# Graph aggregation in three passes over rounded halves, in a kernel of normalisation, graph convolution and mixture of experts

## The diff under test

The copy of the transposed adj out of PSUM becomes adjT_hi, rounded to float32r; VectorE makes adjT_lo from the bank and adjT_hi. GpSimd makes xn_hi and xn_lo from xn. The four products of a group become four times three passes. The aggregation now waits for the split of xn and for both low halves of adjT. In the main loop VectorE makes them just before and just after `weigh(i, 7)`; GpSimd makes its halves after `residual(i.at(1))`.

```diff
@@ -125,8 +125,11 @@
         rs1 = sb("rs1", [P, T])
         nb1 = sb("nb1", [P, T])
         xn = sb("xn", [P, 2, T, D])
+        xn_hi = sb("xn_hi", [P, T, D], F32R)
+        xn_lo = sb("xn_lo", [P, T, D], F32R)
         xb = sb("xb", [P, T, D])
-        adjT = sb("adjT", [P, GG, NC, N])
+        adjT_hi = sb("adjT_hi", [P, GG, NC, N], F32R)
+        adjT_lo = sb("adjT_lo", [P, GG, NC, N], F32R)
 
         aT_hi = sb("aT_hi", [P, TOK], F32R)
         aT_lo = sb("aT_lo", [P, TOK], F32R)
@@ -159,6 +162,7 @@
         yT = sb("yT", [P, TOK])
         o_sb = sb("o_sb", [P, T, D])
         wait_cell = sb("wait_cell", [P, 2])
+        pool_cell = sb("pool_cell", [P, 1])
 
 
         bankA = psum("bankA", [P, TOK])
@@ -204,6 +208,8 @@
         self_added = sem("self_added")
         adjT_ps = sem("adjT_ps")
         adjT_ready = sem("adjT_ready")
+        adjT_lo_ready = sem("adjT_lo_ready")
+        xn_split = sem("xn_split")
         agg_ps = sem("agg_ps")
         ahi_ready = sem("ahi_ready")
         alo_ready = sem("alo_ready")
@@ -351,6 +357,17 @@
                 pool.wait_ge(ln1_small, n.count(4, 3))
                 nc.gpsimd.tensor_tensor(nb1[:], nm1[:], rs1[:], ALU.mult).then_inc(ln1_small, 1)
 
+            def split_xn(n):
+
+                pool.wait_ge(xn_ready, n.count(1, 1))
+
+                after(pool, agg_ps, n.count(1, 0))
+                nc.gpsimd.tensor_tensor(pool_cell[:], half[:, 0:1], minus[:, 0:1], ALU.mult)
+                nc.gpsimd.tensor_copy(xn_hi[:], xn[:, n.parity]).then_inc(xn_split, 1)
+                pool.wait_ge(xn_split, n.count(2, 1))
+                nc.gpsimd.tensor_tensor(xn_lo[:], xn[:, n.parity], xn_hi[:].bitcast(F32),
+                                        ALU.subtract).then_inc(xn_split, 1)
+
             def add_bias(n):
 
                 after(pool, x1_ready, n.count(1, 0))
@@ -393,6 +410,7 @@
                                                   base=-(ROW_TILE + 1) * q - E * part,
                                                   pattern=[[-2, E // 2], [0, P]], channel_multiplier=1))
             const(nc.gpsimd.memset(lg[:], LOWEST))
+            split_xn(first)
             ln1_rstd(first.at(1))
             pool.wait_ge(b2_landed, 16)
             add_bias(first)
@@ -401,6 +419,7 @@
 
             pool.wait_ge(adjT_ps, GG)
             add_self(nc.gpsimd, pool, first.at(1))
+            split_xn(first.at(1))
             ln2(first)
             add_bias(first.at(1))
             residual(first)
@@ -411,6 +430,7 @@
                 ln2(i.at(1))
                 residual(i.at(1))
                 add_bias(i.at(2))
+                split_xn(i.at(2))
 
             def iteration(i):
                 ln2(i.at(1))
@@ -434,7 +455,7 @@
                 act.wait_ge(adjT_ps, n.count(GG, g + 1))
 
                 after(act, agg_ps, n.count(1, 0))
-                nc.scalar.activation(adjT[:, g].rearrange("p c n -> p (c n)"), banks_of(n).adj[g][:],
+                nc.scalar.activation(adjT_hi[:, g].rearrange("p c n -> p (c n)"), banks_of(n).adj[g][:],
                                      ACT.Copy).then_inc(adjT_ready, 1)
 
             def aT_copy(n):
@@ -637,6 +658,15 @@
                                                    rs1[:, t:t + 1], ALU.add, ALU.mult)
                 last.then_inc(xn_ready, 1)
 
+            def adjT_low(n, g):
+
+                dve.wait_ge(adjT_ready, n.count(GG, g + 1))
+
+                after(dve, agg_ps, n.count(1, 0))
+                nc.vector.tensor_tensor(adjT_lo[:, g].rearrange("p c n -> p (c n)"), banks_of(n).adj[g][:],
+                                        adjT_hi[:, g].rearrange("p c n -> p (c n)").bitcast(F32),
+                                        ALU.subtract).then_inc(adjT_lo_ready, 1)
+
             def a_low(n):
 
                 dve.wait_ge(ahi_ready, n.count(1, 1))
@@ -782,6 +812,8 @@
             dve.wait_ge(W1_landed, 16)
             split(W1_hi[:], W1_lo[:], W1_sb[:])
             assert setup.n == SMALL_SETUPS
+            for g in range(GG):
+                adjT_low(first, g)
             ln1_stat(first.at(1))
             normalise(first.at(1))
             a_low(first)
@@ -796,6 +828,8 @@
             setup(nc.vector.tensor_copy(sel[:], sel_f[:]))
             assert setup.n == SETUPS
             ln1_stat(first.at(2))
+            for g in range(GG):
+                adjT_low(first.at(1), g)
             first_residual(first)
             ln2_stat(first)
             a_low(first.at(1))
@@ -809,7 +843,7 @@
             combine_weights(first)
 
             def first_iteration(i):
-                n = i.at(1)
+                n, f = i.at(1), i.at(2)
                 first_residual(n)
                 ln2_stat(n)
                 weigh(i, 0)
@@ -830,7 +864,9 @@
                 choose(n)
                 weigh(i, 6)
                 combine_weights(n)
+                adjT_low(f, 0)
                 weigh(i, 7)
+                adjT_low(f, 1)
 
             def iteration(i):
                 b, n, f = i.at(-1), i.at(1), i.at(2)
@@ -861,7 +897,11 @@
                 choose(n)
                 weigh(i, 6)
                 combine_weights(n)
+                if further:
+                    adjT_low(f, 0)
                 weigh(i, 7)
+                if further:
+                    adjT_low(f, 1)
                 low(i, 4)
 
             def last_iteration(i):
@@ -918,12 +958,14 @@
                 last.then_inc(adjT_ps, 1)
 
             def aggregate(n):
-                pe.wait_ge(xn_ready, n.count(1, 1))
+                pe.wait_ge(xn_split, n.count(2, 2))
                 pe.wait_ge(adjT_ready, n.count(GG, GG))
+                pe.wait_ge(adjT_lo_ready, n.count(GG, GG))
                 for g in range(GG):
                     for c in range(NC):
-                        last = mm(banks_of(n).agg[:, g * N:(g + 1) * N], xn[:, n.parity, g * NC + c, :],
-                                  adjT[:, g, c, :], c == 0, c == NC - 1)
+                        last = three(banks_of(n).agg[:, g * N:(g + 1) * N], xn_hi[:, g * NC + c, :],
+                                     xn_lo[:, g * NC + c, :], adjT_hi[:, g, c, :], adjT_lo[:, g, c, :],
+                                     c == 0, c == NC - 1)
                 last.then_inc(agg_ps, 1)
 
             def ffn1(n, j):
```

## What the kernel has to compute

```python
xn  = layernorm(x)
agg = einsum('bnm,bmd->bnd', adj, xn)
h   = relu(((1 + eps) * xn + agg) @ W1 + b1)      # 128 -> 256
x1  = x + h @ W2 + b2                             # 256 -> 128
z   = layernorm(x1)                               # tokens of the experts
# top 2 of 8 experts by z @ router_w.T, with weights c
out = x1 + z + sum_e c[:, e] * (gelu(z @ w1[e] + mb1[e]) @ w2[e] + mb2[e])
```

## Where the time went without the edit

| What | Value |
|---|---|
| median of three runs | 396.08 us (394.3 to 396.93) |
| the profiled execution: its span | 394.4 us |
| TensorE (PE) busy | 368.5 us, 93% |
| VectorE (DVE) busy | 335.5 us, 85% |
| ScalarE (ACT) busy | 253.4 us, 64% |
| GpSimd (POOL) busy | 118.8 us, 30% |
| chain of work that ended last | PE 82%, DVE 11% |
| one turn, 189.40 to 212.20: PE / DVE / ACT / POOL busy | 22.80 / 20.45 / 16.01 / 7.13 us |
| the same turn: granted TensorE clock | 1.00 |
| two following passes of 512 columns on PE begin at | 205.44 and 205.67 us |
| first aggregation, last aggregation begin at | 13.0 us, 349.0 us or just before |

### One profiled run, no edit

How to read it: one execution, slowest core, us unless ns; L and a number is a source line. 1 busy time by engine, 2 the same in 40 slices (tenths; PEclk the granted TensorE clock), 3 DMA queues, 4 the chain that set the end, 5 groups by cost and what they waited for, 6 DMA issues and landing times.

```text
span 394.4 us, 7134 instructions
## 1 busy us (share of the span) xinstructions
PE 368.5 (93%) x1843; PEld 277.7 (70%) x1843; DVE 335.5 (85%) x1078; ACT 253.4 (64%) x460; POOL 118.8 (30%) x177
## 2 busy tenths in 40 slices
PE   0586899999999999999999999999999999999895
PEld 0465577777777777777777777777777777777564
DVE  2767978989899898989889898989989898987964
ACT  1243686766767586767757666785758666775553
POOL 5607402406061342407042240605124150602000
PEclk9999999999999999999999999999999999999989
DMA  6422000303011030302002030301203030000001
GB/s 190 122 70 81 0 1 3 106 2 107 2 40 67 0 106 0 106 0 88 18 12 94 0 106 0 106 0 34 72 0 106 0 106 0 27 0 22 6 1 55
DMA packets 28242, 18.35 MB, mean 47 GB/s; under 512 B 1042, under 2 KB 28228, under 8 KB 28228
## 3 DMA queue, kind: packets, MB, share of 16 engines
q1 hardware_dynamic: 27904, 17.98, 14.9%
q10 hardware_dynamic: 324, 0.21, 0.3%
HBM read 13.99 MB, written 4.19 MB: 46 GB/s over the span
## 4 chain that ended last, share of the span: by engine, by line
PE 82%; DVE 11%; issue 2%; DMA 2%; ACT 2%; POOL 1%; DVEq 0%; SPq 0%; POOLq 0%
PE bankY L897 26%; PE bankH L897 19%; PE bankB L897 12%; PE bankA L897 9%; PE bankC L897 7%; DVE gc_lo L750 3%; PE bankA L948 2%; PE bankO L970 2%; PE bankB L916 2%; DVE gc L744 2%; PE bankO L1012 2%; DMA adj_sb<-in_adj 2%; ACT zT_hi L467 1%; DVE xn L636 1%; PE bankA L916 1%
## 5 line engine op out<-in xcount | busy, mean ns | idle before, releaser
L486 ACT ACTIVATE g_sb<-bankH,mb1T 128x512 f32<-128x512 f32 x128 | 85.2, 679 | 41.4 <-PE bankH L897 39.8
L750 DVE TENSOR_TENSOR gc_lo<-gc,gc_hi 128x512 fp32r<-128x512 f32 x128 | 100.4, 794 | 7.0 <-ACT gc_hi L494 6.7
L744 DVE TENSOR_TENSOR gc<-g_sb,bankC 128x512 f32<-128x512 f32 x128 | 86.8, 680 | 11.4 <-ACT g_sb L486 4.9
L494 ACT ACTIVATE gc_hi<-gc 128x512 fp32r<-128x512 f32 x128 | 80.3, 629 | 16.0 <-DVE gc L744 12.4
L362 POOL TENSOR_TENSOR ve<-mv,ln_eps 128x4 f32<-128x4 f32 x16 | 3.2, 202 | 203.7 <-DVE mv L664 203.7
L897 PE MATMUL bankY<-gc_hi,w_lo 128*128 128x512 f32 x128 | 57.4, 448 | 1.6 <-DVE gc_lo L750 1.0
L897 PE MATMUL bankH<-zT_hi,w_lo 128*128 128x512 f32 x128 | 53.7, 420 | 0.0
L897 PE MATMUL bankY<-gc_lo,w_hi 128*128 128x512 f32 x128 | 51.0, 398 | 0.0
L897 PE MATMUL bankH<-zT_lo,w_hi 128*128 128x512 f32 x128 | 50.9, 397 | 0.0
L897 PE MATMUL bankH<-zT_hi,w_hi 128*128 128x512 f32 x128 | 50.8, 397 | 0.0
L897 PE MATMUL bankY<-gc_hi,w_hi 128*128 128x512 f32 x128 | 50.8, 397 | 0.0
(11 more groups left out here) (137 smaller groups left out, 632.3 us busy)
## 6 DMA issues: line engine op xcount, KB each, us to landing
adj_sb<-in_adj SPq DMA_DIRECT2D x16, 512.0 KB, 4.0
x_sb<-in_x SPq DMA_DIRECT2D x16, 256.0 KB, 2.9
out<-o_sb SPq DMA_DIRECT2D x16, 256.0 KB, 2.3
w_sb<-in_L_ffn_w SPq DMA_DIRECT2D x2, 512.0 KB, 7.7
W_sb<-in_L_gnn_W ACTq DMA_DIRECT2D x1, 128.0 KB, 4.2
W_sb<-in_L_gnn_W SPq DMA_DIRECT2D x1, 128.0 KB, 9.2
b_bc<-in_L_gnn_b ACTq DMA_DIRECT2D x1, 64.0 KB, 6.4
mb_sb<-in_L_ffn_b SPq DMA_DIRECT2D x4, 4.0 KB
```

What stands on the lines that cost most here:

```text
L486: nc.scalar.activation(g_sb[:, e % DEPTH, :], bankH[e % 2][:], ACT.Gelu, bias=mb1T[:, e:e + 1]).then_inc(g_ready, 1)
L494: nc.scalar.activation(gc_hi[:, e % DEPTH, :], gc[:, e % DEPTH, :], ACT.Copy).then_inc(hi_ready, 1)
L744: nc.vector.tensor_tensor(gc[:, e % DEPTH, :], g_sb[:, e % DEPTH, :], bankC[e % 2][:], ALU.mult).then_inc(gc_ready, 1)
L750: nc.vector.tensor_tensor(gc_lo[:, e % DEPTH, :], gc[:, e % DEPTH, :], gc_hi[:, e % DEPTH, :].bitcast(F32), ALU.subtract).then_inc(lo_read ...
```

## Expected

TensorE was taken to bound the loop, VectorE close behind. Fourteen aggregations at 2.9 us make 41 us, with 1 to 3 us at the start together 43 us: 438 us predicted, range 424 to 453.

## Timing with the edit

Run time went up by 20.0%.

The kernel after the change takes 475.43 us (474.31 to 475.89), against 396.33 us before: a ratio of 1.200, 95% interval 1.197 to 1.204, or 79 us more. The profiled execution spans 473.9 us.

What follows compares the result with a forecast made beforehand.

Steps and rivals of the forecast that it cites:

- the 43 us that were forecast: Whole kernel: fourteen aggregations in the turns at 2.9 us make 41 us, plus 1 to 3 us at the start.
- Slower, and by the wait for the second low half: Loop: aggregation waits for VectorE's two subtractions around the eighth weighing, a 3.7 us stall; slower by over 1% given 93%.
- A turn grows by 2.9 us: Loop: VectorE's ring grows by 1.36 + 2.0 = 3.4 us, or 2.4 if it catches up earlier; 2.9 us taken.
- The aggregation gets 0.5 us shorter: TensorE, each turn: four float32 products, 1.89 us, become twelve 256-column passes, estimated 1.4 us, saving 0.5 us.
- GpSimd's operations cost VectorE time: Loop: GpSimd's two added operations cost more VectorE time, as gc_lo's mean of 811 ns against gc's 680 suggests.
- 1 to 3 us at the start: Kernel start: the split of the first two groups is in the way, adding 1 to 3 us.
- The sum: Whole kernel: 41 us in the turns and 1 to 3 us at the start, together 43 us, giving 438 us.
- the rival: Loop: VectorE's queue closes the stall fully, TensorE saves 16 x 0.5 us, about 389 us; faster by over 1% given 3%.

## Looking back

### Why the prediction was wrong

The change made the kernel 79 us slower, mainly because each aggregation now waits for a low half that VectorE makes at the end of its routing work: 3.9 us in each of 14 turns, 54 us by the waits in the trace. Behind this idle time TensorE's granted clock is 0.50, 1.2 instead of 2.4 GHz, for some microseconds a turn, which costs another 24 us: with the idle time filled by passes whose result is thrown away, the kernel took 451.2 us instead of 475.4. The prediction had the wait right and missed two terms behind it. It let a turn grow by 2.9 us, and at full clock it grew by 3.8 us, some 13 us more over 14 turns; and it had nothing for the fall of the clock, 24 us. Together these are about the 36 us between the 43 us that were forecast and the 79 us that were measured.

The runs split the 80 us between the kernel before, 395.6 us, and the one after, 475.4 us (timed on another occasion, when the kernel before took 396.3 us):

| Kernel | us | step |
|---|---|---|
| before | 395.6 | |
| three passes and GpSimd's halves, VectorE makes no low halves in the loop | 402.8 | +7.2 |
| and VectorE makes two subtractions that nothing waits for | 411.9 | +9.1 |
| and the aggregation waits for them, TensorE kept busy meanwhile | 451.2 | +39.3 |
| and TensorE idle while it waits: the change itself | 475.4 | +24.2 |

The steps hold in this order. The first three sum to 55.6 us, near the 54 us of waits in the trace: in the changed kernel the added work of GpSimd and VectorE is paid for inside the wait, not beside it.

Point by point:

- **Slower, and by the wait for the second low half.** Right. The prediction had the second low half end 3.7 us after the aggregation's old start; the wait measured 3.9 us on average.
- **A turn grows by 2.9 us.** This step failed. It took 3.4 us as the most, VectorE's added work and its own wait for the aggregate, and supposed that VectorE catches up in part, down to 2.4. Twelve turns of the kernel after took 28.18 us each, against 22.58 us before: 5.6 us more. With TensorE kept busy through the wait a turn took 26.40 us, so 3.8 us of the growth are there at full clock, above even the 3.4. Nothing is regained. Once the aggregation has been done, TensorE runs with next to no gap up to the router, so everything there starts as much later as the aggregation did. And VectorE's routing chain behind it got no shorter: 8.1 us from the router's last product to the aggregation, where the prediction's times give 7.7 and TensorE's own work fills 4.0.
- **The clock.** This term was left out. The prediction took TensorE's passes at full speed throughout, as the row of the clock before shows them. It had itself forecast a hole of 3.7 us in a list that had none in the loop, and didn't ask what the granted clock does after one. Its fall cost 24 us, more than half of the 43 us that were forecast in all.
- **The aggregation gets 0.5 us shorter.** At full clock the twelve passes took 1.5 us (218.30 to about 219.8, in the kernel that makes no low halves in the loop), against 1.84 us before (211.98 to 213.82): 0.3 us. In the changed kernel 8 of the 14 turns run it at 1.2 GHz from its first pass on, in 2.7 us (88.02 to 90.72), and the others in part, so what was to be the gain became a loss.
- **GpSimd's operations cost VectorE time.** Right in kind, but not where the prediction saw the sign of it: the subtraction gc_lo of the expert stage, whose mean of 811 ns it took as the sign, took 814 ns on average in the loop before and 791 ns after. Small steps of the routing choice grew instead. The step chosen (128x32 elements), which stands on the chain that TensorE waits for, took 0.52 us in the kernel after while GpSimd ran, and 0.19 us before. The Trainium skill, "SBUF — State Buffer", part "SBUF: two separate sides", says that a VectorE instruction with two inputs in SBUF is held up in full while a GpSimd operation has their shared ports. The trace agrees in the kernel that makes the same low halves a few steps earlier in VectorE's list: the step gap, a subtraction of the routing choice (128x4 elements), 0.17 us in the kernel after, took 0.93 us there and ended within 0.02 us of GpSimd's subtraction.
- **1 to 3 us at the start.** The aggregation of the second group starts at 30.2 us instead of 27.0, 3.2 us later. With two subtractions on VectorE in the place of the low halves, which nothing waits for, it started at 26.9 us with the same instructions ahead of it, so part of these 3 us varies between executions. The first aggregation of the loop starts at 60.2 us instead of 54.1, and 2.7 us of this is its wait for the low half.
- **The sum.** 396 and 43 us make 439 us, not 438, and the rival's 8 us less make 388, not 389. Neither matters beside 79 us.

The rival forecast, that VectorE closes the gap and the kernel gets faster, fell: even without any low halves in the loop the kernel took 402.8 us, not 389. A turn there took 23.07 us, 0.5 us more than before, and in the turn read TensorE waited 0.41 us for the routing weights. How the 7 us above the kernel before divide between such waits, GpSimd's late xn_lo and the start was not tried.

### What to carry to other kernels

Work that moves to an engine with time to spare can still cost its full latency where the bound engine waits for it: look at what the receiving engine does just ahead of it, not at its busy share. Here two subtractions of 0.68 us a turn cost 9 us in all where nothing waited for them, 35 us with the wait and some steps earlier in the list (437.5 against 402.8 us without them), and 73 us where the change has them. And a hole of a few microseconds in TensorE's list may have to be priced twice, for the wait and for the passes behind it at half clock; the granted clock in the stretch behind the hole shows whether that price was paid.

### What the runs showed of the hardware that was not expected

- 224 more passes of 512 columns, some 3.9 us of work in each of 14 turns, made the kernel 24 us faster, as they stood where TensorE would have been idle and kept its granted clock at 1.00.
- The holes ahead of the aggregation, 2.7 us in the first turn of the loop and 3.9 to 4.0 us in the other 13, lowered the clock in every one of the 14 turns, though not at the same point: in one the aggregation ran at full clock for its first six passes (229.93 to 230.7), in eight it ran at half from the first pass on. With the same low halves made a few steps earlier in VectorE's list, holes of 2.1 to 2.4 us lowered it in 6 of 13 turns, and a hole of 2.40 us did so ahead of 188.25 us and not ahead of 290.43 us. What decides it wasn't tried.
- An operation on 128x4 elements took 0.17 us on VectorE in the kernel after, and 0.93 us in the kernel with the low halves earlier, while GpSimd subtracted.
